# Query and key stacks loaded by halves of the heads, sends spread over the body, and a wait for the landing two sends back

## The chip, the cores and the metric

The kernel runs on one core of a Trainium2 chip. The metric is the device time of one execution in microseconds (us). TensorE (PE) multiplies matrices; VectorE (DVE), ScalarE (ACT) and GpSimd (POOL) work element by element; SyncE (SP) only issues transfers. Transfers (DMA) are moved by 16 DMA engines, whoever issues them.

## The reference

Eight sequences of 512 tokens with 256 features go through one transformer block. What matters here:

```python
h = layernorm(x) * (1 + ca) + sa                 # sa, ca, ga, ...: from silu(c) @ wmod, per sequence
q, k, v = split(h @ w_qkv + b_qkv)               # 16 heads of 16 features
attn = softmax(q k^T * 16**-0.5 + mask)          # mask: |i - j| <= 64
x = x + ga * ((attn @ v) @ w_out + b_out)
h = layernorm(x) * (1 + cb) + sb
scores = sigmoid(h @ gate_w.T)                   # 64 experts, 8 chosen per token (4 of 8 groups)
# each token's row goes to its 8 experts, at most 256 rows each, in order of the tokens
y = w_down(silu(w_gate(rows)) * w_up(rows))      # per expert
x = x + gb * sum(weight * y)                     # back to the tokens
```

## The kernel before

The eight sequences are "batches". After a start that prepares batch 0, a loop of eight **bodies** runs. Body b does the attention of batch b, and beside it the front part (norm, projections: names that begin with `a_`) of batch b+1 and the back part (output projection, second norm, routing: names with `c_`) of batch b-1. After the bodies come a tail (the back part of batch 7 and what is left of the sends) and the expert stage, which starts when all rows have been sent.

A body has 20 **slots** (4 groups of 4 heads, 5 tiles of keys each). The dictionary `AT` says in which slot each step of the other batches is issued; every engine runs through the slots in program order and waits on semaphores, so a step that waits holds up all that stands behind it on its engine.

The front part of batch b+1. Four projections of 128 rows (`a_proj`, L899; ScalarE copies each out of PSUM with `a_p32`, L726, and rounds it to bf16, L730). Two give the queries, two the keys; rows 0 to 127 of each are heads 0 to 7, the others heads 8 to 15. GpSimd splits each into three bf16 parts in three steps (`a_split`, L561, L564, L569). There are two buffers of parts, so the rounding of projection j waits until the parts of projection j-2 have been stored. SyncE stores them (`store_parts`, L405) into a scratch tensor and loads them back in another layout (`load_stack`, L417): six transfers for the queries `Qs` in slot 8 and six for the keys `Ks` in slot 11, each over all 16 heads. The first product of batch b+1 with them, in slot 14 of body b (`fills`, L925), waits until both stacks have landed. VectorE takes row maxima of these products (L1192).

The sends. Each of the 4 x 8 pairs of a token tile and a choice is one indirect DMA of GpSimd: 128 rows of 324 float32 go to the slots of their experts (`send`, L607). Body b makes the 32 sends of batch b-2; `SEND` says how many in each slot (slot 22 is slot 2 of that body). Within a slot they stand after GpSimd's other work, and wait for the first `exp` of the slot. The sends of batches 6 and 7 stand in the tail. GpSimd's other work in a body: the row factor of the first norm in slot 1 (L545, once VectorE's statistics are there), `c_xb` in slot 2 (L576), `c_rstd` in slot 6 (L590), 12 split steps in slots 5 to 10, and `c_xs` in slot 11 (L584), whose result SyncE stores in slot 10 of its own order.

SyncE's order in a body: load the next x (L388) and what the back part needs (L394, L395), clear accumulators, then the stores and stacks. In slot 8 ScalarE copies projection 3 out; in slot 7, before `c_xhat` (L764), projection 2. Routing runs on VectorE in slots 12 to 19; there `split_m` (L1201, L1203) also turns the maxima for TensorE.

Of the kernel before, what the change touches and what calls it, by code (L numbers as in the profile page):

```python
# [29 lines left out]
P = 128  # L30
# [26 lines left out]
NPT = 4  # L57

PER = dict(
    xn=T, mcol=1, stats=T, aggr=T, rstd=4, hTp=C, hT=C, proj=4, p32=4, hpart=4, r32=4, mpart=4,  # L60
# [3 lines left out]
    lg=1, ex=1, route=38, pre=T + 1, idc=1, cntp=1, key=2, near=T,  # L64
    qk_ld=192, mrow_ld=64, c_ld=32, x1_st=16,
)
# [4 lines left out]

    stats=(0, 0), a_rstd=(1,), a_norm=(2,), a_mod=(1,), hT=(3, 4), proj=(5, 6, 7, 8),
    split=(5, 5, 6, 6, 7, 7, 8, 8, 9, 9, 10, 10), store=(6, 7, 9, 10), stack=(8, 11), v=(12, 13, 14),

# [5 lines left out]
def at(name, slot):  # L80
# [27 lines left out]
def build(nc, x, w_qkv, b_qkv, w_out, b_out, gate_w, gate_bias, w_gate, w_up, w_down, c, wmod, out):  # L108
    with ExitStack() as ctx:
# [55 lines left out]
        x_ld = [sem("x_loaded_even"), sem("x_loaded_odd")]  # L165
        sent = [sem("rows_sent_even"), sem("rows_sent_odd")]
        s_blank = sem("blank_rows_made")
# [155 lines left out]
        def blank_rows(eng, n):  # L323

            h, q = divmod(n, BLANKS // 2)
            eng.dma_start(empty_rows[h, q], blank[:, h].rearrange("p e c -> p (e c)")).then_inc(s_blank_st, 16)

        def rows_added(eng, e):

            eng.wait_ge(mo["y_st"][e % NY], 32 * (e // NY + 1))  # L330
# [15 lines left out]
        def _(sp):  # L346
# [51 lines left out]
            def store_parts(bt, j):  # L398
                after(sp, "lpart", bt, j + 1)
                after(sp, "mpart", bt, j + 1)  # L400
                after(sp, "hpart", bt, j + 1)
                if j % 2 == 0:
                    after(sp, "qk_ld", bt, 0)
                dst = parts_d[bt.par][j // 2, :, (j % 2) * P:(j % 2 + 1) * P, :]
                sp.dma_start(dst.rearrange("k p s -> p k s"), parts[:, j % 2, :, :]).then_inc(parts_st[j % 2], 16)  # L405

            def load_stack(bt, which):
                parts_stored(sp, bt, 0, which + 1)
                parts_stored(sp, bt, 1, which + 1)
                if not isinstance(bt.b, int) or bt.b >= 2:  # L410
# [72 lines left out]
            for i in range(2):  # L483
                sp.wait_ge(sent[i], 16 * T * K * B // 2)
            for e in range(NX):
# [37 lines left out]
        def _(pool):  # L523
# [74 lines left out]
            def send(bt, i):  # L598

                if i == 0:  # L600
                    pool.wait_ge(s_blank_st, 16 * BLANKS)
                    after(pool, "key", bt, 2)
                    after(pool, "idc", bt, 1)
                    after(pool, "route", bt, PER["route"])
                    after(pool, "h2", bt, 2)
                t, k = divmod(i, K)
                pool.indirect_dma_start(  # L607
                    out=slots_d[:, :], in_=H2[bt.par][:, t, :], in_offset=None,
                    out_offset=bass.IndirectOffsetOnAxis(ap=dest[bt.par][:, t, k:k + 1], axis=0),
                    bounds_check=last_slot, oob_is_err=False).then_inc(sent[bt.par], 16)  # L610

            def send_some(bt, now, slot):
                if SEND.get(SLOTS + slot, 0):
                    after(pool, "exp", now, 2 * slot)
                for i in range(SEND.get(SLOTS + slot, 0)):
                    send(bt, SENT_BEFORE[SLOTS + slot] + i)

            def body(prev, now, nxt):
                for slot in range(SLOTS):
                    g, u = divmod(slot, U)  # L620
                    for _ in at("a_rstd", slot) if nxt else []:
                        a_rstd(nxt)
                    for _ in at("xb", slot) if prev else []:
                        c_xb(prev)
                    for _ in at("c_rstd", slot) if prev else []:
                        c_rstd(prev)
                    for n in at("split", slot) if nxt else []:
                        a_split(nxt, n)
                    for _ in at("xs", slot) if prev else []:
                        c_xs(prev)  # L630
                    if now.b >= 2:
                        send_some(batch(now.b - 2), now, slot)

# [67 lines left out]
        def _(act):  # L701
# [18 lines left out]
            def a_p32(bt, j):  # L720
                after(act, "proj", bt, j + 1)
                if j >= 2:
                    after(act, "lpart", bt, j - 1)
                else:
                    after(act, "lpart", bt, 0)
                sc_.activation(p32[j % 2][:], bA[:, :], ACT.Identity, scale=SCALE if j < 2 else 1.0,  # L726
                               bias=bqk[:, j:j + 1]).then_inc(sems["p32"], 1)
# [30 lines left out]
            def c_xhat(bt):  # L758

                need(act, sent[bt.par], 16 * T * K * (bt.b // 2))  # L760
# [95 lines left out]
        def _(pe):  # L856
# [36 lines left out]
            def a_proj(bt, j):  # L893
                if j == 0:
                    after(pe, "hT", bt, C)
                else:
                    after(pe, "p32", bt, j)
                for k in range(C):
                    last = mm(bA[:, :], wqkv[:, k, j * P:(j + 1) * P], hT[:, k, BAND:BAND + S], start=(k == 0), stop=(k == C - 1))  # L899
                last.then_inc(sems["proj"], 1)  # L900
# [12 lines left out]
            def fills(bt, g, ks):  # L913
# [234 lines left out]
        def _(dve):  # L1148
# [188 lines left out]
            def e_key(bt, bank=bC):  # L1337

                after(dve, "cntp", bt, 1)
                need(dve, sent[bt.par], 16 * T * K * (bt.b // 2))  # L1340
                v.scalar_tensor_tensor(key[:, :, :].rearrange("p t e -> p (t e)"), selb[:], BEHIND, bank[:, 0:T * E],
# [169 lines left out]
```

## Time and profile before

| | |
|---|---|
| Median of 3 runs | 1048.52 us (1047.77 to 1049.43) |
| The profiled execution | 1045.22 us, of which 1043.4 us from its first to its last instruction |
| Busy: PE, DVE, ACT, POOL | 737.8, 542.9, 377.8, 646.5 us |
| Mean granted TensorE clock | 0.845 of full speed |
| Bodies, tail, experts | from about 60 to 651, to 750, to 1043 us |

Times of rows are counted from the first instruction. "Idle before" in brackets is the time in which the engine had nothing to run, with what ended it. The granted clock is 1.00 at 2.4 GHz and 0.50 at 1.2 GHz. A command row of SyncE (SPq) is the time that the issue takes, not the transfer.

### The profile page before, as it was taken

To read this page: it belongs to the slowest core of one execution; us is meant where nothing else is said; L and a number is where in the kernel's file an instruction comes from. 1 tells how busy PE (TensorE), PEld (TensorE's weight loads), DVE (VectorE), ACT (ScalarE), POOL (GpSimd) and SP (SyncE) were. 2 spreads that over 40 slices of the span, in tenths; PEclk is the share of its full clock that TensorE was granted. 3 is DMA by queue.
4 is the path that set the end of the run, shared out by engine and by line. 5 is a ranking of instruction groups with operands and counts; after the bars stand their busy time and mean duration, and the time that the engine had idled before them with its cause. 6 is when DMAs were issued, how large, how long until landed. Compare 5 with 4: busy or idle time off the path is not lost.

```text
span 1043.4 us, 15385 instructions
## 1 busy us (share of the span) xinstructions
PE 737.8 (71%) x4732; PEld 484.5 (46%) x4732; DVE 542.9 (52%) x1974; ACT 377.8 (36%) x827; POOL 646.5 (62%) x592
## 2 busy tenths in 40 slices
PE   4588797887888888887887887210299988888300
PEld 2244455454455455454454454110188876767200
DVE  4464567956856856856856876350022222222028
ACT  3144363462453453462462354100044434434100
POOL 5105053187577577587588567777478888888640
PEclk9879799898897897898898798555599999999755
DMA  7776949229329329229218158800499998888978
GB/s 290 183 304 169 315 184 273 88 90 287 135 89 284 138 87 281 112 68 259 89 58 242 54 179 247 250 9 7 133 218 278 274 262 161 162 159 154 248 193 329
DMA packets 163596, 191.57 MB, mean 184 GB/s; under 512 B 19961, under 2 KB 145045, under 8 KB 163516
## 3 DMA queue, kind: packets, MB, share of 16 engines
q1 hardware_dynamic: 127964, 135.05, 42.6%
q0 software_dynamic: 30720, 38.03, 17.8%
q10 hardware_dynamic: 4832, 17.52, 4.2%
q8 instruction: 38, 0.62, 0.3%
q14 instruction: 42, 0.34, 0.1%
HBM read 100.77 MB, written 110.67 MB: 203 GB/s over the span
## 4 chain that ended last, share of the span: by engine, by line
POOL 25%; DMA 20%; PE 18%; DVE 16%; issue 12%; ACT 4%; SPq 3%; POOLq 0%; ACTq 0%; DVEq 0%
POOL slots_d L607 9%; DMA acc_d<-ys,xg 8%; POOL acc_d L685 7%; DMA Ks<-parts_d 5%; DVE junk L1192 4%; DMA parts_d<-parts 3%; PE scoresT L1124 3%; SPq L417 3%; POOL parts L564 2%; PE scores L925 2%; POOL r L561 2%; POOL parts L569 2%; PE outT L967 2%; PE scoresT L947 2%; PE scoresT L951 2%
## 5 line engine op out<-in xcount | busy, mean ns | idle before, releaser
L607 POOL DMA_INDIRECT slots_d<-H,dest x256 | 255.7, 999 | 95.8 <-issue 62.9
L1192 DVE CUSTOM_DVE_ANT_0 junk<-scores,mask 128x256 bf16<-128x256 f32 x512 | 188.1, 419 | 93.7 <-PE scores L925 92.5
L685 POOL DMA_INDIRECT acc_d<-ys,xg x128 | 198.4, 1550 | 60.9 <-issue 28.9
L738 ACT ACTIVATE PT<-scoresT 128x512 f32<-128x512 f32 (+1 forms) x320 | 155.1, 508 | 222.9 <-PE scoresT L951 220.1
L925 PE MATMUL scores<-Ks,Qs 96*128 96x256 bf16 x512 | 114.1, 310 | 50.1 <-DMA Ks<-parts_d 40.3
L1124 PE MATMUL scoresT<-xgT,wgu 128*128 128x256 f32 x512 | 127.5, 393 | 23.5 <-ACT xgT L829 23.4
L947 PE MATMUL scoresT<-mask,identb 128*128 128x512 bf16 (+1 forms) x320 | 119.6, 374 | 17.6 <-ACT PT L738 10.9
L951 PE MATMUL scoresT<-Qs,Ks 98*128 98x256 bf16 (+1 forms) x640 | 119.1, 271 | 0.0
L1124 PEld LDWEIGHTS scoresT<-xgT,wgu 128*128 128x128 f32 x512 | 96.1, 194 | 48.6 <-ACT xgT L829 35.5
L967 PE MATMUL outT<-PT,Va 128*32 128x256 f32 (+1 forms) x1280 | 94.9, 370 | 0.0
L951 PEld LDWEIGHTS scoresT<-Qs,Ks 98*128 98x128 bf16 x640 | 69.4, 108 | 45.3 <-issue 13.6
L545 POOL TENSOR_SCALAR ve<-mv 128x4 f32<-128x4 f32 x8 | 1.9, 232 | 135.8 <-DVE mv L1160 135.8
L925 PEld LDWEIGHTS scores<-Ks,Qs 96*128 96x128 bf16 x512 | 47.5, 109 | 64.1 <-DMA Ks<-parts_d 34.7
L1465 DVE COPY xgT<-stageA 128x256 f32<-128x256 f32 x32 | 13.6, 425 | 122.4 <-PE stageA L1112 122.4
L899 PE MATMUL stageA<-hT,wqkv 128*128 128x512 f32 x128 | 64.6, 628 | 3.4 <-ACT p L726 2.4
L561 POOL TENSOR_TENSOR r<-p,parts 128x512 f32<-128x512 f32 x32 | 39.7, 1241 | 42.2 <-ACT parts L730 39.0
L909 PE MATMUL stageA<-wqkv,hT 128*128 128x256 f32 x160 | 53.6, 486 | 13.8 <-DVE Va L1175 12.9
L1112 PE MATMUL scores<-ident,xg 128*128 128x128 f32 x128 | 25.0, 278 | 51.9 <-DMA xg<-slots_d 51.9
L947 PEld LDWEIGHTS scoresT<-mask,identb 128*128 128x128 bf16 x320 | 34.2, 107 | 47.8 <-ACT PT L738 22.8
L1465 DVE COPY xgT<-stageC 128x256 f32<-128x256 f32 x32 | 13.6, 425 | 76.0 <-PE stageC L1112 76.0
L1246 DVE TENSOR_TENSOR H<-H,mr 128x1024 f32<-128x1024 f32 x16 | 29.7, 1855 | 42.3 <-ACT H L764 42.1
L909 PEld LDWEIGHTS stageA<-wqkv,hT 128*128 128x128 f32 x160 | 35.7, 237 | 29.7 <-DVE Va L1175 14.5
(193 smaller groups left out, 1206.5 us busy)
## 6 DMA issues: line engine op xcount, KB each, us to landing
xg<-slots_d SPq DMA_DIRECT2D x64, 324.0 KB, 4.4
slots_d<-blank ACTq DMA_DIRECT2D x26, 648.0 KB, 4.0
parts_d<-parts SPq DMA_DIRECT2D x32, 384.0 KB, 2.6
Qs<-parts_d SPq DMA_DIRECT2D x48, 256.0 KB
Ks<-parts_d SPq DMA_DIRECT2D x48, 256.0 KB
acc_d<-zero SPq DMA_DIRECT2D x32, 272.0 KB
wgu<-L_ffn_w_gate_dram SPq DMA_DIRECT2D x64, 128.0 KB, 3.6
wgu<-L_ffn_w_up_dram SPq DMA_DIRECT2D x64, 128.0 KB, 3.7
```

Of the source, the lines that this page charges most:

```text
L561: gp.tensor_tensor(r32[:], p32[j % 2][:], parts[:, j % 2, 0, :], ALU.subtract).then_inc(sems["r32"], 1)
L607: pool.indirect_dma_start(out=slots_d[:, :], in_=H2[bt.par][:, t, :], in_offset=None, out_offset=bass.IndirectOffsetOnAxis(ap=dest[bt.par] ...
L685: pool.indirect_dma_start(out=acc_d[ACC[e]][:, :], in_=ys[e % NY][:, h, :], in_offset=None, out_offset=bass.IndirectOffsetOnAxis(ap=xg[e % ...
L738: sc_.activation(PT[m % NPT][:, :, 0:w], src, ACT.Exp).then_inc(sems["exp"], 1)
L899: last = mm(bA[:, :], wqkv[:, k, j * P:(j + 1) * P], hT[:, k, BAND:BAND + S], start=(k == 0), stop=(k == C - 1))
L909: last = mm(bA[:, i * D:(i + 1) * D], hT[:, k, u * P:(u + 1) * P], wqkv[:, k, 2 * D:3 * D], start=(k == 0), stop=(k == C - 1))
L925: last = mm(bS[n % 2][:, i * 2 * P:(i + 1) * 2 * P], q[0:MROW, h, t * P:(t + 1) * P], kk[0:MROW, h, t * P:(t + 2) * P], start=True, stop=True)
L947: mm(bST[m % 2][:, 0:2 * (hi - lo)].rearrange("p (h q) -> p h q", h=2), identb[:], half.unsqueeze(1).to_broadcast([P, 2, hi - lo]), start= ...
L951: last = mm(bST[m % 2][:, i * (hi - lo):(i + 1) * (hi - lo)], kk[0:KROWS, h, u * P:(u + 1) * P], q[0:KROWS, h, lo:hi], start=False, stop=T ...
L967: last = mm(bO[32 * j:32 * j + 32, lo:hi], Va[bt.par][rows, u, HQ * g + j, :], PT[m % NPT][rows, i, 0:hi - lo], start=(u == 0), stop=(u == ...
L1124: last = mm(bST[par][:, a * CAP:(a + 1) * CAP], wgu[e % NW][:, a, k, :], xgT[par][:, k, :], start=(k == 0), stop=(k == C - 1))
L1192: ins = v.tensor_tensor_reduce(out=junk[:, i, :], in0=bS[n % 2][:, i * 2 * P:(i + 1) * 2 * P], in1=mask[:, edge, :], scale=1.0, scalar=TAK ...
```

## The change

Three edits.

1. **Half stacks.** The projections are made in the order queries 0-7, keys 0-7, queries 8-15, keys 8-15 (`TURN`). A stack load now takes one half of the heads, of queries and keys: 12 transfers of half the size in slot 8, 12 in slot 12. Each half has its semaphore; the products of heads 0 to 7 wait for the first half, those of heads 8 to 15 (first in slot 4 of the next body) for the second. Projections 2 and 3 move from slots 7 and 8 to 8 and 9, the split steps behind them and the last store by up to one slot.
2. **Sends.** They start in slot 1, one or two in each slot. Of the two of a slot, one now stands before the split steps of the slot and waits for its first `exp`, the other stands at the end and waits for its second.
3. **The wait.** In the bodies a send first waits until the send two places ahead of it has landed. The sends of even and of odd place have a semaphore each. In the tail (batches 6 and 7) there is no such wait.

```diff
+TURN = (0, 2, 1, 3)
-    stats=(0, 0), a_rstd=(1,), a_norm=(2,), a_mod=(1,), hT=(3, 4), proj=(5, 6, 7, 8),
-    split=(5, 5, 6, 6, 7, 7, 8, 8, 9, 9, 10, 10), store=(6, 7, 9, 10), stack=(8, 11), v=(12, 13, 14),
+    stats=(0, 0), a_rstd=(1,), a_norm=(2,), a_mod=(1,), hT=(3, 4), proj=(5, 6, 8, 9),
+    split=(5, 5, 6, 6, 7, 7, 8, 9, 9, 10, 10, 11), store=(6, 7, 9, 11), stack=(8, 12), v=(12, 13, 14),
...
-SEND = {22: 2, 23: 2, 24: 2, 25: 1, 26: 1, 27: 1, 28: 1, 29: 1, 30: 1, 31: 2, 32: 2, 33: 3, 34: 2, 35: 2, 36: 2, 37: 2,
-        38: 3, 39: 2}
+SEND = {21: 2, 22: 2, 23: 1, 24: 2, 25: 2, 26: 2, 27: 2, 28: 2, 29: 2, 30: 1, 31: 2, 32: 2, 33: 1, 34: 2, 35: 1,
+        36: 1, 37: 1, 38: 2, 39: 2}
...
-            def load_stack(bt, which):
-                parts_stored(sp, bt, 0, which + 1)
-                parts_stored(sp, bt, 1, which + 1)
...
-                dst = Qs[bt.par] if which == 0 else Ks[bt.par]
-                lo = 0 if which == 0 else BAND
-                for n, pair in enumerate(PAIRS):
-                    src = parts_d[bt.par][which, pair[which]].rearrange("(h d) s -> d h s", d=HD)
-                    sp.dma_start(dst[n:MROW:len(PAIRS), :, lo:lo + S], src).then_inc(sems["qk_ld"], 16)
+            def load_stack(bt, half):
+                parts_stored(sp, bt, 0, half + 1)
+                parts_stored(sp, bt, 1, half + 1)
...
+                heads = slice(half * H // 2, (half + 1) * H // 2)
+                rows = slice(half * P, (half + 1) * P)
+                for which, stack, lo in ((0, Qs, 0), (1, Ks, BAND)):
+                    for n, pair in enumerate(PAIRS):
+                        src = parts_d[bt.par][which, pair[which], rows, :].rearrange("(h d) s -> d h s", d=HD)
+                        sp.dma_start(stack[bt.par][n:MROW:len(PAIRS), heads, lo:lo + S], src
+                                     ).then_inc(sems[("qk_ld", "qk_ld1")[half]], 16)
...
+                before_it = T * K // 2 * (bt.b // 2) + i // 2
+                if bt.b < B - 2 and before_it:
+                    pool.wait_ge(sent[bt.par][i % 2], 16 * before_it)
...
+            def send_some(bt, now, slot, part):
+
+                n = SEND.get(SLOTS + slot, 0)
+                mine = range(0, n, 2) if part == 0 else range(1, n, 2)
+                if mine:
+                    after(pool, "exp", now, 2 * slot + part)
+                for i in mine:
+                    send(bt, SENT_BEFORE[SLOTS + slot] + (i // 2 if part == 0 else (n + 1) // 2 + i // 2))
...
+                    if now.b >= 2:
+                        send_some(batch(now.b - 2), now, slot, 0)
                     for n in at("split", slot) if nxt else []:
                         a_split(nxt, n)
...
                 if g == 0 and ks[0] == 0:
                     after(pe, "qk_ld", bt, 192)
+                if g == QUADS // 2 and ks[0] == 0:
+                    after(pe, "qk_ld1", bt, 192)
```

## Rows read from the trace of the kernel before

**Rows 1.** The page: the chain that ended last, by line, shares of the span.

```profile
POOL slots_d L607 9%; DMA acc_d<-ys,xg 8%; POOL acc_d L685 7%; DMA Ks<-parts_d 5%; DVE junk L1192 4%; DMA parts_d<-parts 3%; PE scoresT L1124 3%; SPq L417 3%; POOL parts L564 2%; PE scores L925 2%; POOL r L561 2%; POOL parts L569 2%; PE outT L967 2%; PE scoresT L947 2%; PE scoresT L951 2%
```

**Rows 2.** Who waited for whom: us in total, times, longest us.

```profile
PE scores L925 <- DMA Ks<-parts_d: 40.3, 8, 9.6
...
POOL slots_d L607 <- ACT PT L738: 31.2, 26, 5.1
```

**Rows 3.** Windows: busy us (instructions) per engine, granted clock, DMA share, GB/s.

```profile
415.60:494.00 78.40, 63.66 (x460) 37.94 (x459) 55.93 (x223) 34.98 (x71) 55.66 (x55) 0.89 0.48 147
...
492.00:496.00 4.00, 2.99 (x16) 1.50 (x17) 2.24 (x10) 0.38 (x1) 1.62 (x2) 0.50 1.07 389
```

**Rows 4.** TensorE in order of time: start, us, line, operation, [idle before, releaser].

```profile
51.00 1.01 PE L925 MATMUL scores<-Ks,Qs 96*128 96x256 bf16 x4 [6.92 <-DMA Ks<-parts_d]
...
110.11 0.61 PE L925 MATMUL scores<-Ks,Qs 96*128 96x256 bf16 x2 [9.60 <-DMA Ks<-parts_d]
...
466.54 0.28 PE L947 MATMUL scoresT<-mask,identb 128*128 128x256 bf16 x1 [1.33 <-ACT PT L738]
...
469.42 0.65 PE L1015 MATMUL stageC<-ident,H 128*128 128x128 f32 x4 [1.22 <-DVE H L1246]
...
487.86 0.42 PE L947 MATMUL scoresT<-mask,identb 128*128 128x256 bf16 x1
...
493.01 0.61 PE L925 MATMUL scores<-Ks,Qs 96*128 96x256 bf16 x2 [4.51 <-DMA Ks<-parts_d]
```

**Rows 5.** GpSimd in order of time, body 5, from its slot 1 on.

```profile
438.81 0.23 POOL L545 TENSOR_SCALAR ve<-mv 128x4 f32<-128x4 f32 x1 [6.64 <-DVE mv L1160]
...
450.55 0.97 POOL L607 DMA_INDIRECT slots_d<-H,dest  x1 [0.30 <-issue]
...
453.75 1.15 POOL L561 TENSOR_TENSOR r<-p,parts 128x512 f32<-128x512 f32 x1 [2.22 <-ACT parts L730]
...
462.28 1.08 POOL L607 DMA_INDIRECT slots_d<-H,dest  x1 [0.17 <-issue]
...
464.70 1.15 POOL L569 TENSOR_TENSOR parts<-r,parts 128x512 bf16<-128x512 f32 x1
...
478.87 2.37 POOL L584 TENSOR_TENSOR x<-x,mr 128x1024 f32<-128x1024 f32 x1
```

**Rows 6.** SyncE's transfer commands in order of time, body 5.

```profile
468.49 3.83 SPq L417 DMA_DIRECT2D Qs<-parts_d  x6
...
485.78 0.60 SPq L388 DMA_DIRECT2D xt<-L_attn_x_dram  x1
```

**Rows 7.** The chain in order of time: start, us, what.

```profile
406.80 7.52 DMA Ks<-parts_d
...
601.95 3.77 DMA Qs<-MT
...
743.49 2.09 DMA slots_d<-H,dest
```

**Rows 8.** ScalarE in order of time, body 5.

```profile
463.94 2.06 ACT L764 ACTIVATE H<-x,nmean,rs 128x256 f32<-128x256 f32 x4
...
468.58 0.63 ACT L730 ACTIVATE parts<-p 128x512 bf16<-128x512 f32 x1
```

**Rows 9.** VectorE in order of time: the start, body 4, body 5.

```profile
47.64 0.68 DVE L1442 TENSOR_TENSOR onT<-onT,x 8x512 f32<-8x512 f32 x1
...
405.02 0.17 DVE L1201 TENSOR_SCALAR M<-mrowmax 128x16 bf16<-128x16 f32 x1
...
478.43 2.85 DVE L1201 TENSOR_SCALAR M<-mrowmax 128x16 bf16<-128x16 f32 x1
```

**Rows 10.** Transfers by line, KB each, median us from issue to landing.

```profile
xt<-L_attn_x_dram SPq DMA_DIRECT2D x8, 512.0 KB, 9.0
...
acc_d<-ys,xg POOLq DMA_INDIRECT x128, 5.2
```

**Rows 11.** GpSimd at the end of the last body.

```profile
650.45 0.72 POOL L576 TENSOR_TENSOR gbo<-mr,bo 128x256 f32<-128x256 f32 x1 [0.61 <-DMA mr<-mod_d]
```

More of the change, by code:

```diff
@@ L165, in build @@
         x_ld = [sem("x_loaded_even"), sem("x_loaded_odd")]
-        sent = [sem("rows_sent_even"), sem("rows_sent_odd")]
+        sent = [[sem(f"{k}_rows_sent_{n}") for k in ("even", "odd")] for n in ("even", "odd")]
         s_blank = sem("blank_rows_made")
@@ L326, in blank_rows, with rows_sent @@
             eng.dma_start(empty_rows[h, q], blank[:, h].rearrange("p e c -> p (e c)")).then_inc(s_blank_st, 16)
+        def rows_sent(eng, par, n):
+            for k in range(2 if n else 0):
+                eng.wait_ge(sent[par][k], 16 * T * K // 2 * n)
         def rows_added(eng, e):
@@ L401, in store_parts @@
                 after(sp, "hpart", bt, j + 1)
-                if j % 2 == 0:
+                if j == 0:
                     after(sp, "qk_ld", bt, 0)
-                dst = parts_d[bt.par][j // 2, :, (j % 2) * P:(j % 2 + 1) * P, :]
+                    after(sp, "qk_ld1", bt, 0)
+                f = TURN[j]
+                dst = parts_d[bt.par][f // 2, :, (f % 2) * P:(f % 2 + 1) * P, :]
                 sp.dma_start(dst.rearrange("k p s -> p k s"), parts[:, j % 2, :, :]).then_inc(parts_st[j % 2], 16)
-            def load_stack(bt, which):
-                parts_stored(sp, bt, 0, which + 1)
-                parts_stored(sp, bt, 1, which + 1)
-                if not isinstance(bt.b, int) or bt.b >= 2:
+            def load_stack(bt, half):
+                parts_stored(sp, bt, 0, half + 1)
+                parts_stored(sp, bt, 1, half + 1)
+                if bt.b >= 2:
                     after(sp, "STp", Batch(bt.b - 1, 0, 0), 0)
-                dst = Qs[bt.par] if which == 0 else Ks[bt.par]
-                lo = 0 if which == 0 else BAND
-                for n, pair in enumerate(PAIRS):
-                    src = parts_d[bt.par][which, pair[which]].rearrange("(h d) s -> d h s", d=HD)
-                    sp.dma_start(dst[n:MROW:len(PAIRS), :, lo:lo + S], src).then_inc(sems["qk_ld"], 16)
+                heads = slice(half * H // 2, (half + 1) * H // 2)
[5 more added lines that the diff above has]
+                                     ).then_inc(sems[("qk_ld", "qk_ld1")[half]], 16)
             def body(prev, now, nxt):
@@ L483, in _ @@
             for i in range(2):
-                sp.wait_ge(sent[i], 16 * T * K * B // 2)
+                rows_sent(sp, i, B // 2)
             for e in range(NX):
@@ L609, in send @@
                     out_offset=bass.IndirectOffsetOnAxis(ap=dest[bt.par][:, t, k:k + 1], axis=0),
[L610 to L616, printed above, removed]
+                    bounds_check=last_slot, oob_is_err=False).then_inc(sent[bt.par][i % 2], 16)
+            def send_some(bt, now, slot, part):
[5 more added lines that the diff above has]
+                    send(bt, SENT_BEFORE[SLOTS + slot] + (i // 2 if part == 0 else (n + 1) // 2 + i // 2))
             def body(prev, now, nxt):
@@ L631, in body @@
                     if now.b >= 2:
-                        send_some(batch(now.b - 2), now, slot)
+                        send_some(batch(now.b - 2), now, slot, 1)
             a_rstd(batch(0))
@@ L725, in a_p32 @@
                     after(act, "lpart", bt, 0)
-                sc_.activation(p32[j % 2][:], bA[:, :], ACT.Identity, scale=SCALE if j < 2 else 1.0,
-                               bias=bqk[:, j:j + 1]).then_inc(sems["p32"], 1)
+                f = TURN[j]
+                sc_.activation(p32[j % 2][:], bA[:, :], ACT.Identity, scale=SCALE if f < 2 else 1.0,
+                               bias=bqk[:, f:f + 1]).then_inc(sems["p32"], 1)
                 after(act, "p32", bt, j + 1)
@@ L758, in c_xhat @@
             def c_xhat(bt):
-                need(act, sent[bt.par], 16 * T * K * (bt.b // 2))
+                rows_sent(act, bt.par, bt.b // 2)
                 after(act, "h2Tp", bt, 0)
@@ L897, in a_proj @@
                     after(pe, "p32", bt, j)
+                f = TURN[j]
                 for k in range(C):
-                    last = mm(bA[:, :], wqkv[:, k, j * P:(j + 1) * P], hT[:, k, BAND:BAND + S], start=(k == 0), stop=(k == C - 1))
+                    last = mm(bA[:, :], wqkv[:, k, f * P:(f + 1) * P], hT[:, k, BAND:BAND + S], start=(k == 0), stop=(k == C - 1))
                 last.then_inc(sems["proj"], 1)
@@ L1339, in e_key @@
                 after(dve, "cntp", bt, 1)
-                need(dve, sent[bt.par], 16 * T * K * (bt.b // 2))
+                rows_sent(dve, bt.par, bt.b // 2)
                 v.scalar_tensor_tensor(key[:, :, :].rearrange("p t e -> p (t e)"), selb[:], BEHIND, bank[:, 0:T * E],
```

2 lines of the change are left out of this document (1 added, 1 removed).

## The prediction

> **What bounds the kernel now.** I read the page's chain first [rows 1]. It is spread over POOL, DMA, PE and DVE: no engine sets the time alone, hand-overs do. `Ks<-parts_d` with 5% of 1043 us is a transfer that someone waits for. The list of waits says who: TensorE, 40.3 us in 8 times [rows 2], one per batch. TensorE in order of time puts them in slot 14 of the bodies [rows 4]: 6.92 us at the start, 9.60 in body 0, and 40.3 - 6.92 - 9.60 = 23.8 in bodies 1 to 6, about 4.0 each. The windows show a body of 78.4 us in which no engine is full: PE 63.7, DVE 55.9, POOL 55.7 [rows 3]. Behind the wait TensorE's granted clock is 0.50 for some microseconds [rows 3].
>
> How a body runs, in body 5. At 438.81 GpSimd gets the statistics [rows 5]. After its sends it takes the first split step at 453.75 and ends the sixth at 464.70 + 1.15 = 465.85. The store lands when SyncE can issue the first stack, at 468.49 [rows 6], so a store takes 2.64 us. TensorE is in slot 14 at 487.86 and stands until 493.01 for the keys [rows 4]. The transfer of the keys in body 4 landed 7.52 us behind its last command [rows 7]. So the part that counts is from the statistics to slot 14 (49 us), then the wait, then the rest of the body, which VectorE's routing and maxima fill.
>
> **Half stacks, the wait removed.** The first half needs only the first two projections, whose six split steps end at 465.85 before. The new order puts more sends ahead of them: eight instead of six before the first step (2, 2, 1, 2 and the first of slot 5). A send in a row costs 0.97 + 0.30 = 1.27 us; the sixth ended at 451.52 and GpSimd then idled 2.22 us [rows 5]. Two more end at 454.1, so the first step slips by about 0.5. Between the first and the sixth step stand four sends instead of two, 2 x 1.1 us (1.08 and a gap [rows 5]). Together 2.7 us: the sixth step ends at 468.5, the store lands at 471.2. Twelve commands at 3.83 / 6 = 0.64 us [rows 6] end at 478.9. The last lands 2.1 us later if it meets nothing, as the last send did, 7.5 us if it fares like the keys [rows 7]: 481.0 to 486.4. Both are before 487.86. The wait is gone: 9.6 in body 0 and 23.8 in bodies 1 to 6. At the start the products also wait for the gates, made at 47.64 + 0.68 = 48.3 [rows 9]; of 51.00 - 48.3 the gain is 2.7 at most, and I take 2.6. The second half is needed in slot 4 of the next body, over 20 us after slot 12.
>
> With the wait the fall of the clock behind it goes: TensorE's products take 0.61 us there [rows 4]. Mostly VectorE sets the pace there, so I take 0.7 per body of a bound of 0 to 1.4: +4.9 for seven.
>
> The Trainium skill speaks against halving: "DMA: Bandwidth & Descriptors", section Bandwidth, asks for transfers of 1 MiB or more, and these become 128 KB. By its fit (section Anatomy of one DMA) 24 transfers one after another would cost 24 x 2.3 us instead of 12 x 2.6, as an estimate: 24 us more per batch, and the sum would end above 1048. The trace doesn't agree: the commands overlap at 0.64 us each [rows 6].
>
> **What the moved steps cost.** Projection 2 leaves slot 7, so ScalarE starts `c_xhat` (463.94 [rows 8]) some 3 us earlier, and the two waits of TensorE that hang on it, 1.33 and 1.22 [rows 4], go. Against that, projection 3 is now copied in slot 9, and its rounding waits for the store of projection 1: 471.2 instead of the 468.58 of rows 8. Behind it on ScalarE stand the copy of the turned rows and the exponentials of slot 10. TensorE, which would be there at about 468, stands some 3 us, and its clock falls again: up to 2.5 us more. Lower bound 0, upper bound 3 + 2.5 = 5.5, less the 2.5 gained. Part is absorbed further on: in body 5 VectorE's `M` took 2.85 us instead of 0.17 [rows 9], just while GpSimd ran `c_xs` (478.87 for 2.37 [rows 5]), and Va and slot 13 waited for it. In the new order `c_xs` is late by five more sends, at about 485, and meets other work. I take -0.6 for each of bodies 2 to 6: -3.
>
> The skill's "SBUF — State Buffer", section Who interferes with whom, has the reason: VectorE in a two-port mode and GpSimd exclude each other for a whole instruction. By that rule the block only changes its victim (up to 2.7 us per body back); I count neither gain nor loss.
>
> **Behind the stacks on SyncE's queue** stands the next x. Before, its command was at 485.78 [rows 6]. Now: `c_xs` ends at about 487.5, a store of 2.6, twelve commands of 0.64, hence 498. It lands in 9.0 us at the median [rows 10]: 507. The statistics that need it end 1.6 us before the 438.81 of the next body, 438.81 + 74 = 512.8. Hidden, by 4 us. In body 0 the same sum is near zero, so I take 1 off.
>
> **Sends and the wait for landings.** GpSimd idles 6.64 + 2.22 and about 31.2 / 6 = 5.2 us in a body [rows 2, 5], 14 in all; a body of 74 leaves it 9.5, less 1 for 32 more wait instructions. Where sends stand in a row, places i-2 and i are 2 x 1.27 = 2.55 us apart. Alone, a send lands 2.09 us after its start [rows 7]: no cost. With weights being loaded an 8 KB transfer took 3.77 [rows 7]; the scatters of the expert stage take 5.2 [rows 10]. With a DMA share of 0.48 [rows 3] I take the middle of 2.09 and 3.77, about 2.9; some ten pairs in a row then cost 10 x 0.35 = 3.5 us, within the idle 8.5. Zero on the path. At the end of body 7 GpSimd waits for `mr` anyway [rows 11]; the tail and the experts don't change.
>
> **Sum.** 2.6 + 9.6 + 23.8 + 4.9 - 3 - 1 = 36.9. From the profiled 1045.2 that gives 1008.3. The median of the runs is 3.3 above the profiled time: 1011.6, so 1011.
>
> **The rivals.**
> A. The likeliest, as above: own range 1000 to 1022. 0.62.
> B. The store is the new wait: ScalarE's late rounding costs its full 5.5 - 2.5 and the fall of the clock isn't made up, or x lands late. About 4 us for each of five bodies, less the 3 counted: 1011 + 17 = 1028, range 1022 to 1044. For it: rows 8 show ScalarE held at this point already. Against: body 4 was 5 us later than body 5 at `M` (405.02 against 478.43 - 78.4 = 400.0 [rows 9]), yet its keys landed at 414.3 [rows 7], in step with 493.01 - 78.4, and its slot 14 wasn't late. 0.19.
> C. No gain: as B, and every second landing late. 1046 to 1051. 0.04.
> D. Slower: waiting for landings makes GpSimd the bound. It decides where ten pairs in a row cost more than the idle 8.5 plus the gain of 37 / 6 = 6.2 per body: a mean landing above 2.55 + 1.47 = 4.0 us. At the 5.2 of the scatters: 26.5 - 14.7 = 11.8 for each of six bodies, 1048 + 71 = 1119. At 4.3: 1065. For it: 3.77 and 5.2 in rows 7 and 10. Against: those met other traffic all the time, and a body's mean DMA share is 0.48 [rows 3]. 0.10.
> E. Slots 9 to 11 gain as well and the block of `M` is gone: 5 x 2.5 more, 996. 0.05.
>
> That the wait simply stays, because a half lands no sooner, I exclude by 486.4 < 487.86.
>
> A change below 0.2% (2 us) is what a measurement of this kernel can't tell from none. Faster: A, B, E, 0.86, of which I give 0.02 to an unknown loss: 0.84. Same 0.04, slower 0.12. The range leaves out D, C and the ends of B and E: 997 to 1040.
>
> **What the profile after would show.** The wait of L925 for a stack: from 40.3 to under 5. The body: 73 to 75 us instead of 78.4; if over 76, look at ScalarE's L730 waiting for `parts_d<-parts` in slot 9 (B) and at VectorE's statistics waiting for x. GpSimd: sends that wait for `slots_d` show D; over 10 us per body would be its mark. Commands of L417: 192 of about 0.6 us. `M` at 0.2 us in all bodies, or another VectorE operation in its place. The tail as before. Wrong would be the prediction if landings under load are longer than 4 us, or if the 0.6 for the moved steps is off by several us.

## The result, and the profile after

The changed kernel takes 1066.14 us (median of 10 runs, 1063.54 to 1072.96), the kernel before 1048.16 us in the same comparison (10 runs, 1044.5 to 1050.47). The ratio is 1.0184, 95% interval 1.0159 to 1.0208: 18 us slower. Forecast were 1011 us and a range that ended at 1040; the case that came true, D, had 0.10.

The profiled execution has a span of 1068.1 us and a mean granted clock of 0.832, against 1043.4 us and 0.845 before. First the waits of the changed kernel (us in total, times, longest), as in [rows 2]:

```profile
POOL slots_d L621 <- DMA slots_d<-H,dest: 90.3, 42, 6.3
...
ACT H L784 <- POOL nmean L607: 46.6, 7, 32.7
...
PE stageC L1038 <- ACT onT L790: 28.5, 6, 6.1
...
ACT p L746 <- POOL parts L580: 20.5, 5, 4.1
PE scoresT L970 <- DMA Qs<-MT: 19.9, 8, 5.1
```

TensorE's 40.3 us for the key stack are gone: that step worked. New is the first row. GpSimd stands 90.3 us for the landing of an earlier send. New as well is TensorE behind `onT`, ScalarE's copy of the turned rows, 28.5 us in six bodies; before, these products never waited for it. ScalarE's `p`, the copy of a projection out of PSUM, now waits 20.5 us for GpSimd's split steps. And TensorE's wait for `Qs<-MT`, an 8 KB transfer, has grown from 6.7 us in five waits to 19.9 in eight.

GpSimd in order of time (start, us, operation, [idle before, releaser]), at the start of body 5 and at its end, against [rows 5]:

```profile
437.76 0.98 POOL L621 DMA_INDIRECT slots_d<-H,dest  x1 [0.30 <-issue]
438.96 0.23 POOL L556 TENSOR_SCALAR ve<-mv 128x4 f32<-128x4 f32 x1 [0.22 <-DVE mv L1183]
...
452.02 0.97 POOL L621 DMA_INDIRECT slots_d<-H,dest  x1 [2.40 <-DMA slots_d<-H,dest]
...
510.97 0.97 POOL L621 DMA_INDIRECT slots_d<-H,dest  x1 [3.21 <-DMA slots_d<-H,dest]
514.88 0.98 POOL L621 DMA_INDIRECT slots_d<-H,dest  x1 [2.94 <-DMA slots_d<-H,dest]
517.87 0.97 POOL L621 DMA_INDIRECT slots_d<-H,dest  x1 [2.02 <-DMA slots_d<-H,dest]
...
522.63 0.23 POOL L556 TENSOR_SCALAR ve<-mv 128x4 f32<-128x4 f32 x1 [0.86 <-DVE mv L1183]
```

Ahead of the norm factors (`ve`) GpSimd used to idle 6.64 us. Now it comes to them almost straight from its last send, with 0.22 or 0.86 us of idle (0.07 ahead of bodies 3 and 4): it sets the length of the body. The window of that body (us per engine, granted clock, DMA share, GB/s), against [rows 3]:

```profile
438.96:522.63 83.67, 68.59 (x461) 40.78 (x459) 55.82 (x225) 35.00 (x72) 55.91 (x56) 0.83 0.39 130
```

The same 55.9 us of GpSimd work fill 83.7 us instead of 78.6. Where the 24.7 us of the two profiled spans arise can be read off the starts of `ve` and, at the end, of c_xb's `gbo`. Up to body 2 the changed kernel is ahead: `ve` at 191.98 us against 203.5, a gain of 11.5. Bodies 2 to 5 take 84.0, 81.9, 81.0 and 83.7 us where each took 78.5, a loss of 16.8. Body 6 up to the `gbo` of body 7 (603.80 against 588.8) loses 9.8, and from there to the tail (675.50 against 650.45) another 10.0. Together 25.1 us late at the tail; after it nothing changes. The chain that ended last (start, us, what) shows the last of these stretches as landings in single file:

```profile
649.03 3.19 DMA slots_d<-H,dest
...
652.98 3.57 DMA slots_d<-H,dest
...
657.30 3.81 DMA slots_d<-H,dest
...
661.87 6.49 DMA slots_d<-H,dest
...
669.11 4.65 DMA slots_d<-H,dest
...
675.50 0.75 POOL gbo L587
```

In bodies 0 and 1 no rows are sent, and there the change gains. From body 2 on they are, and there it loses.

### The profile page after: what moved, and what is told of

Read it like the earlier page. It is cut to its first block, busy times and chain, and to the rows that moved or that the text cites. A ratio compares the mean times of both kernels' runs of the same rounds, so it can differ in the third digit from the quotient of the medians.

```text
span 1068.1 us, 15673 instructions
## 1 busy us (share of the span) xinstructions
PE 745.3 (70%) x4732; PEld 488.4 (46%) x4732; DVE 536.9 (50%) x1974; ACT 376.3 (35%) x827; POOL 648.2 (61%) x592
## 4 chain that ended last, share of the span: by engine, by line
PE 26%; DMA 22%; POOL 18%; DVE 13%; issue 12%; ACT 5%; SPq 2%; ACTq 1%; POOLq 0%; DVEq 0%
DMA acc_d<-ys,xg 9%; POOL slots_d L621 8%; DMA slots_d<-H,dest 7%; POOL acc_d L704 6%; PE scoresT L1147 3%; DMA Qs<-MT 3%; PE scores L948 3%; DVE junk L1215 3%; PE scoresT L970 3%; PE scoresT L974 2%; PE stageC L1045 2%; PE stageA L920 2%; PE stageA L930 2%; PE outT L990 2%; SPq L427 2%
## 5 line engine op out<-in xcount | busy, mean ns | idle before, releaser
L621 POOL DMA_INDIRECT slots_d<-H,dest x256 | 259.1, 1012 | 174.7 <-DMA slots_d<-H,dest 90.3
L970 PE MATMUL scoresT<-mask,identb 128*128 128x512 bf16 (+1 forms) x320 | 121.2, 379 | 32.5 <-DMA Qs<-MT 19.9
L974 PE MATMUL scoresT<-Qs,Ks 98*128 98x256 bf16 (+1 forms) x640 | 121.3, 274 | 0.0
L920 PE MATMUL stageA<-hT,wqkv 128*128 128x512 f32 x128 | 68.5, 661 | 4.6 <-ACT p L746 3.6
L572 POOL TENSOR_TENSOR r<-p,parts 128x512 f32<-128x512 f32 x32 | 43.2, 1351 | 33.9 <-ACT parts L750 32.4
L970 PEld LDWEIGHTS scoresT<-mask,identb 128*128 128x128 bf16 x320 | 33.9, 106 | 65.1 <-ACT PT L758 29.2
L930 PE MATMUL stageA<-wqkv,hT 128*128 128x256 f32 x160 | 43.5, 413 | 12.8 <-DVE Va L1198 12.0
L849 ACT ACTIVATE xgT<-scores 128x256 f32<-128x256 f32 x64 | 24.8, 387 | 67.4 <-PE scores L1135 67.4
L862 ACT ACTIVATE ys<-outT,xg 128x256 f32<-128x256 f32 x64 | 26.9, 471 | 58.7 <-DMA acc_d<-ys,xg 52.2
```

The source lines that it names most:

```text
L572: gp.tensor_tensor(r32[:], p32[j % 2][:], parts[:, j % 2, 0, :], ALU.subtract).then_inc(sems["r32"], 1)
L621: pool.indirect_dma_start(out=slots_d[:, :], in_=H2[bt.par][:, t, :], in_offset=None, out_offset=bass.IndirectOffsetOnAxis(ap=dest[bt.par] ...
L920: last = mm(bA[:, :], wqkv[:, k, f * P:(f + 1) * P], hT[:, k, BAND:BAND + S], start=(k == 0), stop=(k == C - 1))
L930: last = mm(bA[:, i * D:(i + 1) * D], hT[:, k, u * P:(u + 1) * P], wqkv[:, k, 2 * D:3 * D], start=(k == 0), stop=(k == C - 1))
L970: mm(bST[m % 2][:, 0:2 * (hi - lo)].rearrange("p (h q) -> p h q", h=2), identb[:], half.unsqueeze(1).to_broadcast([P, 2, hi - lo]), start= ...
L974: last = mm(bST[m % 2][:, i * (hi - lo):(i + 1) * (hi - lo)], kk[0:KROWS, h, u * P:(u + 1) * P], q[0:KROWS, h, lo:hi], start=False, stop=T ...
```

## The experiments

Twelve kernels ran in four groups, each beside the kernel before (1049.1, 1048.9, 1048.4 and 1046.0 us in turn). In the texts "the wait" is the one for the landing two places ahead. The edits of the change are taken apart first.

**Without the wait.** Half stacks, new counts and new order stay.

```diff
-                before_it = T * K // 2 * (bt.b // 2) + i // 2
-                if bt.b < B - 2 and before_it:
-                    pool.wait_ge(sent[bt.par][i % 2], 16 * before_it)
```

> The changed kernel without its third edit: no send waits for a landing. In the trace of the changed kernel bodies 2 to 6 take 82.6 us each instead of 78.5, body 7 takes 71.7 instead of 61.7, and sends wait 90 us for landings. Theory W (the landing wait makes GpSimd the bound): bodies 2 to 6 fall to 74 to 76 us, body 7 to 60 to 62, the whole to about 1015 us, and at most 1025. Theory M (the moved steps cost it: more sends ahead of the split steps, the rounding on ScalarE held by them): body 7 falls, but bodies 2 to 6 stay near 80, the whole ends at 1040 to 1050.

Measured: 1047.3 us (1043.6 to 1049.7), ratio 0.998 (0.9958 to 1.0002). So the wait costs 18.9 us, all that the change loses. But without it there is no gain either, as theory M had it: something eats the 37 us of the forecast.

**Half stacks alone.** Old counts, old place of the sends, no wait.

```diff
-SEND = {21: 2, 22: 2, 23: 1, 24: 2, 25: 2, 26: 2, 27: 2, 28: 2, 29: 2, 30: 1, 31: 2, 32: 2, 33: 1, ...
+SEND = {22: 2, 23: 2, 24: 2, 25: 1, 26: 1, 27: 1, 28: 1, 29: 1, 30: 1, 31: 2, 32: 2, 33: 3, ...
-                    if now.b >= 2:
-                        send_some(batch(now.b - 2), now, slot, 0)
```

> Only the first edit: half stacks, with the sends in the slots and the order of the kernel before and without a landing wait. Theory W: much the same as with all but the wait, about 1015 us. Theory M: clearly faster than that one, 1000 to 1012 us, with ScalarE's wait for the split steps in slot 9 gone. If the half stacks themselves bring nothing: 1045 to 1050.

Measured: 1007.4 us (1005.5 to 1009.9), ratio 0.959 (0.956 to 0.963). The half stacks give 41.7 us, inside theory M's range, with the moved projections and split steps that belong to them. Body 5 is 72.9 us long, bodies 2 to 4 are 72.5 to 74.6. GpSimd in body 5, and SyncE's commands for the first half, the second half and the next x:

```profile
412.95 0.23 POOL L556 TENSOR_SCALAR ve<-mv 128x4 f32<-128x4 f32 x1 [4.98 <-DVE mv L1175]
...
427.90 1.16 POOL L572 TENSOR_TENSOR r<-p,parts 128x512 f32<-128x512 f32 x1 [2.22 <-ACT parts L742]
...
438.90 1.96 POOL L580 TENSOR_TENSOR parts<-r,parts 128x512 bf16<-128x512 f32 x1
```

```profile
445.09 3.81 SPq L427 DMA_DIRECT2D Qs<-parts_d  x6
448.95 3.81 SPq L427 DMA_DIRECT2D Ks<-parts_d  x6
...
458.91 3.79 SPq L427 DMA_DIRECT2D Qs<-parts_d  x6
462.74 4.37 SPq L427 DMA_DIRECT2D Ks<-parts_d  x6
467.15 0.59 SPq L395 DMA_DIRECT2D xt<-L_attn_x_dram  x1
```

The second product of the first half, the sixth split step, ends at 438.90 + 1.96 = 440.86, which is 27.9 us behind `ve`; before it was 27.0 (465.85 - 438.81). The half stacks also bring a wait that wasn't in the forecast, and the 41.7 us are what is left with it:

```profile
PE scoresT L962 <- DMA Qs<-MT: 24.6, 9, 3.9
```

In the kernels with half stacks this wait is 16.5 to 27.5 us, in those with whole stacks 6.1 to 7.1. On the chain the transfer takes 5.5 to 7.6 us in bodies 1 to 5 of this kernel, where the chain before has 1.98 to 3.77. What makes it late was not tested.

**The wait alone** on the kernel before, with its whole stacks and old sends.

```diff
+                before_it = T * K // 2 * (bt.b // 2) + i // 2
+                if bt.b < B - 2 and before_it:
+                    pool.wait_ge(sent[bt.par][i % 2], 16 * before_it)
```

> The kernel before with the third edit alone. Theory W: its sends stand closer together than in the changed kernel, so the wait costs more: 1065 to 1095 us, nearly all of it in bodies 2 to 7. Theory M: within 5 us of the kernel before.

Measured: 1094.6 us, ratio 1.042 (1.038 to 1.046), at the upper end of theory W's range. The waits of that kernel:

```profile
POOL slots_d L618 <- DMA slots_d<-H,dest: 93.9, 52, 5.4
...
PE scores L938 <- DMA Ks<-parts_d: 42.1, 7, 9.7
```

About the same standing costs 45.5 us here and 18.9 us behind the spread sends. Part of that is only that the spread kernel had more idle time to lose; see the half stacks with the wait below.

**The new sends alone:** whole stacks, new counts and order, no wait. The diff is that of the change without its stack part and without its wait.

> The kernel before with the second edit alone: sends spread from slot 1 on, one of the two of a slot ahead of the split steps, no landing wait, whole stacks. Theory W: 1040 to 1052 us. Theory M: slower than before by 8 to 20 us, 1056 to 1068, because the split steps and so both stacks land later while TensorE already waits for the second one.

Measured: 1087.2 us, ratio 1.035 (1.032 to 1.039), above the 1056 to 1068 of theory M. The spread costs 38 us on the whole stacks as well: it isn't its meeting with the half stacks that costs. But the waits are others: TensorE stands 62.1 us for the keys instead of 40.3 and never for `onT`, and VectorE's `x` and `sfc` (see below) take 17.7 us more. Which part of the spread costs, the next two tell.

**Order alone and counts alone,** both on half stacks without the wait. The first keeps the old counts and sends the first half of a slot's rows ahead of the split steps; the second has the new counts, all sent at the end of the slot.

```diff
 # order alone
-                        send_some(batch(now.b - 2), now, slot)
+                        send_some(batch(now.b - 2), now, slot, 0)      (ahead of the split steps)
+                        send_some(batch(now.b - 2), now, slot, 1)      (behind them)
 # counts alone: the sends of slots 1 to 9
-22: 2, 23: 2, 24: 2, 25: 1, 26: 1, 27: 1, 28: 1, 29: 1
+21: 2, 22: 2, 23: 1, 24: 2, 25: 2, 26: 2, 27: 2, 28: 2, 29: 2
```

> Half stacks, no landing wait, the counts per slot of the kernel before, but the new order within a slot (the first of its sends ahead of the split steps). Half stacks alone took 1007 us, with the new counts and the new order 1047. Theory O (it is the order that delays the split steps): 1035 to 1047. Theory C (it is how many sends stand before the sixth split step: here 9 against 8, and 12 in the change): 1008 to 1016.

> Half stacks, no landing wait, the new counts per slot, but all sends of a slot at its end as before. Theory O: 1005 to 1015. Theory C (11 sends before the sixth split step, and GpSimd's later c_xs and split steps meet VectorE operations that they block): 1035 to 1047.

Measured: order alone 1014.9 us, ratio 0.968 (0.963 to 0.973), counts alone 1027.7 us, ratio 0.981 (0.977 to 0.986). On the 1007.4 us of the half stacks these are +7.4 and +20.3, and both together +39.9. Both parts cost, and 12 us come only with both. Order alone fell where theory C had it; counts alone fell between the two theories, 7 us below C's 1035.

**Half stacks with the wait,** old sends.

> Half stacks and the landing wait, sends in the slots and order of the kernel before. If the gains and costs add: 1007 + 45 = 1053 us. Theory W (with the wait GpSimd sets the length of a body, whatever the stacks do): only the start and bodies 0 and 1 gain, some 12 us, so 1078 to 1090.

Measured: 1071.0 us, ratio 1.021 (1.015 to 1.027): the wait costs 63.5 us here, most of all. GpSimd stood 103.9 us in 67 waits. Neither sum came true, 1053 or 1078 to 1090. What theory W says of the body is in the traces: bodies 2 to 5 take 82.0 to 84.7 us here, 81.0 to 84.0 in the changed kernel and 83.5 to 86.3 with whole stacks and old sends. With this wait GpSimd sets their length in all three, with under 1 us of idle ahead of `ve`, so the half stacks and the spread can hardly show. The changed kernel's 1066.1 isn't clear of the 1071.0 either: their intervals against the kernel before overlap.

**The wait four places back,** in the changed kernel, on four semaphores in turn.

```diff
-                before_it = T * K // 2 * (bt.b // 2) + i // 2
+                before_it = T * K // 4 * (bt.b // 2) + i // 4
-                    pool.wait_ge(sent[bt.par][i % 2], 16 * before_it)
+                    pool.wait_ge(sent[bt.par][i % 4], 16 * before_it)
```

> The changed kernel, but a send waits for the landing four places ahead of it (four semaphores). Sends stand at least 1.27 us apart, so two places bind above 2.55 us of landing, four above 5.1. Theory W1 (landings of 3 to 6 us): most of the 19 us that the wait cost come back, 1047 to 1053. Theory W2 (it is the extra instruction in the queue, not the landing): no change, 1062 to 1068.

Measured: 1047.5 us, ratio 1.000 (0.997 to 1.002), against 1047.3 without any wait. GpSimd idles ahead of `ve` again and stands 8.6 us for landings in the whole kernel. So it is the landing time that costs, and not the wait instructions or the extra semaphores.

**Three, then five sends moved behind the split steps,** on half stacks, no wait. This goes the other way from the new counts.

```diff
-SEND = {22: 2, 23: 2, 24: 2, 25: 1, 26: 1, 27: 1, 28: 1, 29: 1, 30: 1, 31: 2, 32: 2, 33: 3, 34: 2, 35: 2, 36: 2, 37: 2, ...
+SEND = {22: 2, 23: 2, 24: 2, 28: 1, 29: 1, 30: 1, 31: 2, 32: 2, 33: 3, 34: 2, 35: 3, 36: 3, 37: 3, ...      (three)
+SEND = {22: 2, 23: 2, 24: 2, 30: 1, 31: 3, 32: 3, 33: 3, 34: 2, 35: 3, 36: 3, 37: 3, ...                    (five)
```

> Half stacks alone (1007.4 us), and the three sends of slots 5, 6 and 7 moved behind the split steps, to slots 15 to 17. It goes the other way from the new counts, which put five more sends between slot 3 and slot 9 and cost 20.3 us with the half stacks. Theory C (what counts is how many sends stand between the norm factors and the sixth split step, each delaying the first half stack and ScalarE's late rounding): two to three sends fewer there, the sixth split step ends about 2.5 us earlier, 438.4 instead of 440.9 in the time of that body, and 1 to 3 us are gained per body for six bodies: 990 to 1001. Rival K (the sends between the split steps were already hidden, since what releases them is ScalarE or VectorE; only what is added on top of 18 counts costs): 1005 to 1010. Rival L (the late slots are full: three sends more there delay the norm factors of the next body): above 1010, with the 5 us for which GpSimd idles ahead of the norm factors reduced by 3 times 1.27.

> As the kernel with three sends moved behind the split steps, and two more (those of slots 8 and 9) moved as well, so that no send stands between the first and the last split step. Theory C: the second half's steps come earlier as well, but the first half stack gains nothing more than with three; 988 to 1001, at most 3 us beside the kernel with three. Rival L (late slots full): 1.27 us more for each of five sends in front of the next norm factors is 6.4 us, more than the 5 us that GpSimd idles there, so a loss of 1.4 us per body against its own gain: 998 to 1012.

Measured: 997.3 us (995.2 to 1000.3), ratio 0.951 (0.948 to 0.954), and 993.3 us (991.6 to 995.2), ratio 0.947 (0.944 to 0.949). More sends ahead of the split steps cost and fewer gain, as theory C says, with the sixth split step 1.7 us earlier where 2.5 were expected. The kernel with five is the fastest of all that ran, 55 us below the kernel before; its 4.0 us on the one with three are little more than the spread of the runs. GpSimd from a body's last send to the next one's `ve` in it:

```profile
472.60 0.97 POOL L618 DMA_INDIRECT slots_d<-H,dest  x1 [0.30 <-issue]
473.65 0.23 POOL L556 TENSOR_SCALAR ve<-mv 128x4 f32<-128x4 f32 x1
```

The body is 70.0 us (403.69 to 473.65), and GpSimd has no idle left ahead of `ve`: here ends what moving sends can give. Rival L had the queue full as it came, but priced it as a loss.

**c_xs later.** The changed kernel without the wait, with GpSimd's `c_xs` and the store of x1 moved to slot 13.

```diff
-x1_store=(10,), xs=(11,)
+x1_store=(13,), xs=(13,)
```

> The changed kernel without the wait for landings (1047.3 us), with GpSimd's addition c_xs and the store of x1 behind it moved from slots 11 and 10 to slot 13. There VectorE's sfc addition (L1276) took 2.62 us instead of 0.43 while c_xs ran beside it. Theory P (VectorE's operations with two operands stand still while GpSimd reads, so the new order's cost is in part such meetings): sfc is short again, but in slot 13 VectorE has its routing, so another of its two-operand operations may be hit; if none is, 2 us less in each of five bodies, 1035 to 1040. Rival Q (the block only moves, or is absorbed by the waits behind it): 1044 to 1050. Above 1052 would say that the later store of x1 delays the loads behind it.

Measured: 1036.6 us (1035.4 to 1046.6, 5 runs), ratio 0.988 (0.985 to 0.990), 10.7 below the kernel it is made from. `sfc` takes 0.43 us in all bodies again, so it was `c_xs` that stretched it. But the profiled execution is the one of 1046.6 us, with a mean granted clock of 0.839 where the other four have 0.855 to 0.859; its bodies 2 to 5 take 80.4 to 82.0 us, as without the edit, and its VectorE still stands in `x`. So the median agrees with theory P, and no trace shows how the time was won.

**Five sends moved, and the wait four places back.**

> Half stacks and no send between the split steps (993.3 us), with a send waiting for the landing four places ahead of it. In that kernel GpSimd's queue is full: the norm factors follow the last send with no idle, so a wait that binds there lengthens the body, unlike in the kernel with the spread sends, where GpSimd idled 9 us ahead of the norm factors and the wait four back cost nothing (1047.5 against 1047.3). Sends in a row start 1.27 us apart, so four back is 5.1 us. Theory W (what costs is only the landings longer than the distance to the place waited for): 25 sends stand in one row, landings of 2.6 to 4.7 us pass free, those of 5.1 to 6.5 bind by up to 1.4; the longest of the chains showed two or three such per body, so 1 to 3 us per body, 1000 to 1012. Rival F (landings under this load stay below 5.1 on average and the waits cost only their instructions): 992 to 997. Rival G (a row of 25 sends queues up, landings grow with the row, and all of its last ones bind): 1015 or more.

Measured: 1016.6 us (1015.8 to 1021.4), ratio 0.973 (0.969 to 0.976): 23.3 us more than without the wait (by the two ratios 27, as the kernel before ran 2.4 us shorter in this group). Theory W had 1000 to 1012. The same wait was free behind the spread sends. The price fits rival G, but not G's reason, that landings grow along the row. GpSimd, SyncE, and the window of the wait:

```profile
471.39 0.97 POOL L621 DMA_INDIRECT slots_d<-H,dest  x1 [1.78 <-issue]
...
475.22 0.97 POOL L621 DMA_INDIRECT slots_d<-H,dest  x1 [0.30 <-issue]
478.81 0.97 POOL L621 DMA_INDIRECT slots_d<-H,dest  x1 [2.61 <-DMA slots_d<-H,dest]
480.08 0.97 POOL L621 DMA_INDIRECT slots_d<-H,dest  x1 [0.30 <-issue]
```

```profile
460.47 3.83 SPq L427 DMA_DIRECT2D Qs<-parts_d  x6
464.35 5.26 SPq L427 DMA_DIRECT2D Ks<-parts_d  x6
469.65 0.59 SPq L395 DMA_DIRECT2D xt<-L_attn_x_dram  x1
470.34 0.63 SPq L401 DMA_DIRECT2D xc<-L_attn_x_dram  x1
```

```profile
475.00:479.00 4.00, 1.61 (x12) 0.41 (x11) 3.58 (x21) 0.66 (x2) 1.17 (x2) 0.79 1.03 389
479.00:492.00 13.00, 10.71 (x77) 6.04 (x77) 10.36 (x50) 3.75 (x7) 9.95 (x11) 0.67 0.28 97
```

The send of 478.81 waits for that of 471.39, four places ahead, which took some 7 us to land. Up to 479 the second half stack, x, xc, mr and the zeros are on their way, and the DMA share is 1.03. Behind 479 the share falls to 0.28, and the ten sends that follow in the same row run 1.27 us apart without standing. Landings are late while the other traffic is heavy, and not by their place in the row. All landing waits of that kernel are 24.6 us, and it loses 23.3: with no idle ahead of `ve`, the wait is paid in full, to what two medians can tell.

## Why the prediction was wrong

**The half stacks: right.** They were to give 41 us before the costs of the moved steps and of x (2.6 + 9.6 + 23.8 + 4.9) and gave 41.7. The body was to be 74 us and is 72.5 to 74.6. That the sum fits so well is in part luck: the start gained 1.1 us (51.00 to 49.93) instead of 2.6, and the new wait for `Qs<-MT` wasn't in it. The twelve commands take 3.81 + 3.81 us, as reckoned, x is hidden but for one wait of 2.4 us at the start of body 1, and the tail is the same. The clock's part was reckoned from rows and not measured alone: body 5 of the half stacks has a granted clock of 0.92 against 0.89 before. The Trainium skill's rule against small transfers, in "DMA: Bandwidth & Descriptors", section Bandwidth, asks for 1 MiB or more; the measurement decides against it here, since 128 KB transfers that overlap cost SyncE 0.64 us each and the halving gained 41.7.

**The moved steps: the larger error.** "I take -0.6 for each of bodies 2 to 6: -3" was the step; the new counts and order cost 39.9 us on the half stacks and 38 on the whole ones. The mechanism of rival B was there and mis-sized. B had 4 us per body; 39.9 over the six bodies that send are 6.7. The moved projections are not in this: they are part of the 41.7. The kernels side by side, in us, show two parts. The split step is that of the body that begins between 403 and 435 us; the last three columns are totals over the kernel.

| Kernel, no wait for landings | Time | End of the sixth split step behind `ve` | TensorE for `onT` | VectorE `x` | VectorE `sfc` |
|---|---|---|---|---|---|
| Five sends moved behind | 993.3 | 25.6 | 2.0 | 11.1 | 3.4 |
| Three moved behind | 997.3 | 26.2 | 2.0 | 11.1 | 3.4 |
| Half stacks alone | 1007.4 | 27.9 | 12.1 | 11.1 | 3.4 |
| With the new order | 1014.9 | 29.2 | 13.3 | 11.1 | 3.4 |
| With the new counts | 1027.7 | 29.9 | 19.2 | 12.5 | 12.2 |
| With both | 1047.3 | 33.2 | 24.1 | 20.9 | 7.8 |

In the body shown for the new counts the step is early; in the others it is 30.5 to 30.8.

The first part is the chain that the prediction described. A send between two split steps makes the second late, ScalarE's next rounding waits for that step and for the store, and `onT` stands behind it on ScalarE. Here it is in the kernel with both, without the wait; ScalarE, then TensorE, then the windows:

```profile
467.80 0.69 ACT L743 ACTIVATE p<-stageA,bqk 128x512 f32<-128x512 f32 x1 [3.96 <-POOL parts L580]
470.35 0.63 ACT L747 ACTIVATE parts<-p 128x512 bf16<-128x512 f32 x1 [1.86 <-DMA parts_d<-parts]
470.89 0.58 ACT L787 ACTIVATE onT<-stageC 128x512 f32<-128x512 f32 x1
```

```profile
471.61 1.03 PE L1035 MATMUL stageC<-ident,H 128*128 128x128 f32 x4 [4.66 <-ACT onT L787]
...
487.41 3.78 PE L927 MATMUL stageA<-wqkv,hT 128*128 128x256 f32 x8 [4.06 <-DVE Va L1195]
```

```profile
466.00:472.00 6.00, 1.34 (x17) 0.88 (x15) 1.47 (x8) 2.33 (x6) 5.23 (x6) 0.97 0.32 106
472.00:476.00 4.00, 4.00 (x27) 2.71 (x25) 1.08 (x5) 2.22 (x5) 3.54 (x4) 0.61 0.65 202
```

ScalarE stands twice, TensorE 4.66 us, and once TensorE works again its granted clock is 0.61. Before, it never stood there. The prediction let the sixth step slip by 2.7 us, from 27.0 behind `ve`; it ends 33.2 behind, 6.2 later, 5.3 of it by the sends. The prediction also had only the store behind the rounding. The wait of ScalarE's `p` for GpSimd's `parts`, 3.96 us here, was missing. Over the kernel it is 19.8 us, 12.0 with the new counts, 8.5 with the new order, and none in the three kernels above them in the table.

The second part was dismissed: "`c_xs` is late by five more sends ... and meets other work", and "I count neither gain nor loss". VectorE and GpSimd in the same kernel:

```profile
450.01 3.34 DVE L1247 TENSOR_TENSOR x<-x,xc 128x512 f32<-128x512 f32 x1
...
484.14 2.62 DVE L1276 TENSOR_TENSOR sfc<-sc,gbias 128x256 f32<-128x256 f32 x1
```

```profile
450.51 1.18 POOL L572 TENSOR_TENSOR r<-p,parts 128x512 f32<-128x512 f32 x1
451.62 1.18 POOL L575 TENSOR_TENSOR parts<-p,parts 128x512 bf16<-128x512 f32 x1
...
484.11 2.35 POOL L595 TENSOR_TENSOR x<-x,mr 128x1024 f32<-128x1024 f32 x1
```

Elsewhere `x` takes 0.69 us and `sfc` 0.43. Here each ends only behind GpSimd's additions beside it, 2.65 and 2.19 us more. The table has 9.8 us of it in `x` and 4.4 in `sfc`, of which the half stacks with either edit alone show 0 or 10.2: which operation is hit hangs on a microsecond. In the kernel before it was only `M`, up to 2.7 us at a time [rows 9], and that loss didn't go away either (19.9 us in `M` against 23.2). The Trainium skill, "SBUF — State Buffer", section Who interferes with whom, states both kinds: a two-port mode, and a VectorE instruction with two SBUF inputs beside a GpSimd instruction that reads SBUF. The trace agrees with both. The prediction used only the first.

The two parts are 12.0 us in `onT` and 14.2 in `x` and `sfc`. Beside them stand 6.1 us more of TensorE waiting for Va, and its work at the lower clock behind each wait. How the 39.9 divide among them is not shown, for a longer operation or wait need not lengthen the body. With order alone the two parts are 1.2 of 7.4 us. Between the kernels with three and five sends moved VectorE's `M` falls from 30.5 to 13.4 us in all, and the time by only 4.0. The block was not taken away by itself, except with `c_xs` moved, where the trace doesn't show the gain. What the runs show is that the place and number of the sends cost it.

**The wait: the error that made it slower.** "With a DMA share of 0.48 I take the middle of 2.09 and 3.77, about 2.9 ... Zero on the path." The distance, 2.55 us, was right. The landings were mis-sized. On the chain of the changed kernel they are 2.5 to 6.5 us in the bodies, and 2.08 only in the tail, alone. The longest is off the chain. The send of 350.26 waits for that of 341.32, which took some 8 us; the DMA share from 342 to 350 is 0.95 to 1.01:

```profile
341.32 1.20 POOL L621 DMA_INDIRECT slots_d<-H,dest  x1 [1.76 <-ACT PT L758]
...
350.26 0.97 POOL L621 DMA_INDIRECT slots_d<-H,dest  x1 [6.30 <-DMA slots_d<-H,dest]
```

Landings bind 42 times, 90.3 us in all: 15 us for each of six bodies, where the prediction had 3.5. Their mean over all sends, on which rival D turns, isn't known, as the trace shows a landing only where something waits for it. The mistake is one of averages: a share of about 0.5 in the mean is 1.03 for a while and 0.28 for another, and the sends wait during the first. The Trainium skill, "DMA: Bandwidth & Descriptors", section Anatomy of one DMA, puts a transfer at about 2.0 us and its bytes; for the 166 KB of a send that is some 2.4 us, as an estimate. The last send's 2.08 is near it, the landings under load are not.

What the wait costs depends on the idle time that it meets. Idle ahead of `ve` or `gbo` was 48 us without the wait in the changed kernel (10.1, 11.0, 9.8, 9.1 and 7.8), 25 in the half stacks alone, none with five sends moved. Waits of 90.3, 103.9 and 24.6 us cost 18.9, 63.5 and 23.3 us. The first two come 23 and 15 us lower than waits less idle. In the kernel before, 93.9 us of waits met 27 us of idle and cost 45.5, 21 lower. GpSimd has gaps inside the body too, ahead of the first split step for one; that they make up the rest was not measured.

**The rivals.** D came true in its mechanism, GpSimd as the bound, and D's 1065 for a mean landing of 4.3 is near the 1066.1. That is in part luck: D let the half stacks keep their gain of 37 us, of which edit two had already taken all. A needed both small prices, and each was off by over 15 us. The signs named as fatal, landings over 4 us and a price of the moved steps off by several us, were both there; of the first it isn't known for how many sends.

## What to carry to other kernels

Where a queue both issues transfers and makes values that others wait for, sends belong behind those values. With 7, 9, 12 and 18 sends ahead of a body's last split step the half stacks took 993, 997, 1007 and 1028 us. A limit on transfers in flight has its price in the landing time at the busiest moment, not in the mean share: place the limit so far back that the longest landing seen passes (here some 8 us, at 1.27 us a send; more than four places back was not tried), and count its standing in full where its engine has no idle left. When work of GpSimd moves, look in VectorE's rows at each operation that it will newly lie beside; those with two SBUF operands took up to 2.7 us more here, though not all of that reached the time. And load smaller pieces with an eye on the small transfers that run beside them.

## What the runs showed of the hardware

An indirect send of 128 rows lands 2.08 us after its start when alone, and 7 to 8 us after it when the DMA share is about 1. Four places back, the wait was free with sends spread over the body, and it cost 23.3 us where they stand in a row across the loads of the second half stack. VectorE's `x<-x,xc` took 3.34 us instead of 0.69 beside two of GpSimd's additions, longer than either of them (1.18 us each): it stood through both, though it had begun 0.5 us ahead of the first, while GpSimd issued a send. The 8 KB transfer `Qs<-MT` takes 2 to 3.8 us on the chain of the kernel before and up to 7.6 with half stacks.
